# Four of eight residual subtractions moved from VectorE to GpSimd in a routed expert layer

**Trace summary.** One profiled execution on the slowest core, in us unless ns is written; L12 is line 12 of the kernel. 1 busy time (PEld: TensorE's weight loads), 2 busy tenths in 40 slices (PEclk: granted clock), 3 DMA queues, 4 the chain that ended last, 5 costly groups with the idle time before them and its releaser, 6 DMA issues.

```text
span 170.6 us, 3174 instructions
## 1 busy us (share of the span) xinstructions
PE 129.9 (76%) x882; PEld 119.6 (70%) x882; DVE 88.7 (52%) x228; ACT 71.8 (42%) x191; POOL 89.1 (52%) x111
## 2 busy tenths in 40 slices
PE   6899995775759999999999997999998898200000
PEld 6799893674549999999999997988788787100000
DVE  1135997999094364555544454433434334027992
ACT  3127982890022465555555553553543545000000
POOL 3862000008771477777777777777777775400000
PEclk9999999996555899999999999999999999955555
DMA  3999978421330033222322322322223421069994
GB/s 109 308 248 335 289 225 297 159 100 36 103 109 31 31 108 101 76 96 94 116 94 89 125 98 66 115 90 102 97 74 110 85 103 69 0 213 355 375 383 151
DMA packets 20619, 24.59 MB, mean 144 GB/s; under 512 B 2522, under 2 KB 18266, under 8 KB 20604
## 3 DMA queue, kind: packets, MB, share of 16 engines
q1 hardware_dynamic: 12428, 10.63, 20.2%
q0 software_dynamic: 3824, 9.58, 17.9%
q10 hardware_dynamic: 4352, 4.20, 7.1%
HBM read 16.00 MB, written 9.31 MB: 148 GB/s over the span
## 4 chain that ended last, share of the span: by engine, by line
PE 41%; DVE 15%; issue 14%; DMA 13%; POOL 10%; SPq 2%; ACT 2%; DVEq 0%; POOLq 0%; ACTq 0%
PE ps_a L731 14%; PE ps_b L753 10%; POOL xt_sb L335 7%; DMA gu_stage<-y_dram 5%; DMA y_dram<-xt_sb,scatter_idx 5%; PE ps_b L741 4%; PE ps_b L621 4%; PE ps_a L719 3%; DMA x_sb<-x 3%; POOL y_dram L342 3%; PE ps_a L638 2%; DVE w_lo L485 2%; DVE w_lo L480 2%; DVE x_sb L608 2%; DVE cond_diag L253 2%
## 5 line engine op out<-in xcount | busy, mean ns | idle before, releaser
L335 POOL DMA_INDIRECT xt_sb<-z_dram,gather_idx x39 | 40.8, 1046 | 35.3 <-DVE gather_idx L557 23.8
L342 POOL DMA_INDIRECT y_dram<-xt_sb,scatter_idx x39 | 39.3, 1008 | 18.6 <-issue 10.3
L586 DVE TENSOR_TENSOR ht_lo<-ps_b,ht_hi 88x256 fp32r<-88x256 f32 x39 | 16.4, 421 | 37.6 <-ACT ht_hi L420 37.6
L414 ACT ACTIVATE xt_sb<-ps_b 128x256 f32<-128x256 f32 x39 | 15.0, 385 | 29.7 <-DMA y_dram<-xt_sb,scatter_idx 19.9
L731 PE MATMUL ps_a<-w_hi,zt_hi 128*128 x78 | 23.7, 386 | 0.6 <-ACT zt_hi L401 0.6
L753 PE MATMUL ps_b<-w_hi,ht_hi 88*128 x78 | 19.4, 331 | 4.4 <-ACT ht_hi L420 4.0
L408 ACT ACTIVATE xt_sb<-ps_a 128x176 f32<-128x176 f32 x39 | 12.4, 317 | 19.1 <-PE ps_a L731 18.9
L579 DVE TENSOR_TENSOR xt_sb<-ps_a,xt_sb 128x176 f32<-128x176 f32 x39 | 13.2, 337 | 13.4 <-ACT xt_sb L408 13.4
L731 PE MATMUL ps_a<-w_lo,zt_hi 128*128 x78 | 19.9, 337 | 0.0
L731 PE MATMUL ps_a<-w_hi,zt_lo 128*128 x78 | 19.5, 333 | 0.0
L571 DVE TENSOR_TENSOR zt_lo<-ps_a,zt_hi 128x256 fp32r<-128x256 f32 x39 | 16.4, 420 | 5.3 <-ACT zt_hi L401 5.3
(11 more groups left out here) (113 smaller groups left out, 184.6 us busy)
## 6 DMA issues: line engine op xcount, KB each, us to landing
x_sb<-x SPq DMA_DIRECT2D x4, 512.0 KB, 6.0
z_dram<-z_rows SPq DMA_DIRECT2D x4, 512.0 KB, 3.4
gu_stage<-y_dram SPq DMA_DIRECT2D x8, 256.0 KB, 8.0
d_stage<-y_dram ACTq DMA_DIRECT2D x8, 256.0 KB, 8.4
out<-x_sb ACTq DMA_DIRECT2D x8, 256.0 KB, 5.0
gu_stage<-w_gate SPq DMA_DIRECT2D x4, 352.0 KB, 5.6
gu_stage<-w_up SPq DMA_DIRECT2D x4, 352.0 KB, 6.7
d_stage<-w_down SPq DMA_DIRECT2D x4, 352.0 KB
```

The source lines that it names most:

```text
L335: pool.indirect_dma_start(out=z_in[:, t % ZB, :], out_offset=None, in_=z_dram, in_offset=bass.IndirectOffsetOnAxis(ap=gather_idx[:, t:t + ...
L342: pool.indirect_dma_start(out=y_dram, out_offset=bass.IndirectOffsetOnAxis(ap=scatter_idx[:, t:t + 1], axis=0), in_=y_sb[:, t % YB, :], in ...
L414: act.activation(y_sb[:, t % YB, :], y_bank[t % 2], ACT.Copy).then_inc(y_done, 1)
L586: dve.tensor_tensor(ht_lo[0:IH, t % 2, :, :].rearrange("p k s -> p (k s)"), ht_bank[t % 2], ht_hi[0:IH, t % 2, :, :].rearrange("p k s -> p ...
```

**Old kernel.**

| what | value |
|---|---|
| median of three runs | 174.12 us (171.71 to 175.02) |
| the profiled execution, its own time | 172.78 us |
| its span | 170.6 us |
| busy: PE, PEld, DVE, ACT, POOL | 76%, 70%, 52%, 42%, 52% |
| chain of waits, by engine | PE 41%, DVE 15%, issue 14%, DMA 13%, POOL 10% |
| granted TensorE clock, mean | 0.887 of full speed |

**Reference program.**

```python
z = einsum('bct,bcd->bdt', x, cond_weights[token_id])          # 64 x 32 x 256
probs = softmax(einsum('bsh,he->bse', z, Wr))
topk_w, topk_idx = top_k(probs, 2)
topk_w = topk_w / sum(topk_w, axis=-1)
combine = einsum('bsk,bske->bse', topk_w, one_hot(topk_idx, 8))
g = einsum('bsh,ehi->besi', z, Wg)
u = einsum('bsh,ehi->besi', z, Wu)
y = einsum('besi,eih->besh', silu(g) * u, Wd)
out = x + einsum('bse,besh->bsh', combine, y)
```

**Change tried.** GpSimd makes gate/up low pieces 2 and 3 and down low pieces 0 and 1, ahead of its first gather. VectorE keeps gate/up pieces 0 and 1 where they were, and makes down pieces 2 and 3 behind the indices; nothing is left between `zt_low(0)` and tile 0's `gated`. ScalarE copies the first two down pieces to `w_hi` in the middle of its copies of z, instead of after them.

```diff
@@ GpSimd, behind its constants, ahead of gather @@
+            for n in range(2, 2 * KT):
+                pool.wait_ge(gu_hi_done, n + 1)
+                pool.tensor_tensor(gu_table(w_lo, n), gu_staged(n), gu_table(w_hi, n).bitcast(F32),
+                                   ALU.subtract).then_inc(gu_lo_done, 1)
+            for n in range(2):
+                pool.wait_ge(d_hi_done, n + 1)
+                pool.tensor_tensor(d_table(w_lo, n), d_staged(n), d_table(w_hi, n).bitcast(F32),
+                                   ALU.subtract).then_inc(d_lo_done, 1)
@@ ScalarE @@
                 act.activation(z_rows[:, 2 * n:2 * n + 2, :].rearrange("p g h -> p (g h)"), z_bank[n % 4],
                                ACT.Copy).then_inc(z_done, 1)
+                if n == G // 4 - 1:
+                    for m in range(2):
+                        high_parts_down(m)
...
-            for n in range(2 * KT):
+            for n in range(2, 2 * KT):
                 high_parts_down(n)
@@ VectorE @@
             dve.tensor_tensor(scatter_idx[:, :], row_out[:, :], second_off[:, :], ALU.add).then_inc(sidx_done, 1)
 
             for n in range(2, 2 * KT):
-                low_parts_gate_up(n)
-            low_parts_down(0)
+                low_parts_down(n)
...
             zt_low(0)
-            for n in range(1, 2 * KT):
-                low_parts_down(n)
             for t in range(NTILE):
                 gated(t)
```

**Outcome.** Run time went up by 3.2%.

The changed kernel takes 178.79 us (median of 4 runs, 178.40 to 179.31) against 174.07 us for the kernel before (4 runs, 171.71 to 175.02): the ratio is 1.032, with a 95% interval of 1.021 to 1.043. It is slower by 4.7 us, or 3.2%. The profiled execution took 178.66 us, and its span is 176.7 us. A ratio of two kernels leaves disturbed executions out, so that it need not be the ratio of the two medians.

The account below looks back on a forecast made before the run. Bound by VectorE's routing up to the first gather, then by the first tiles and GpSimd's gather and scatter queue. Sum: 174.1 - 1.2 + 9 + 1 = 183 us; predicted 182 us, range 172.5 to 186.

Parts of the forecast that it names:

- what the change takes off the path is small: At tile 0's gating: three down subtractions (3.48 us) held it, TensorE idle 1.48 us; 1.2 us gained.
- the four GpSimd subtractions take about 11 us: In GpSimd's idle 23.75 us before its gathers: bounds 2.3 to 20 us, 11 us taken, ending before the indices would.
- a routing step that reads two SBUF tiles waits: In VectorE's routing: such a step was assumed to wait until GpSimd's running subtraction is over.
- 9 of the 11 us fall on the chain: In VectorE's routing: seven of twelve steps behind 24.41 us read two SBUF tiles, so about 9 us are lost.
- TensorE loses about 1 us to a lower clock: On TensorE, idle longer: it may lose another microsecond to a lower granted clock.
- the sum: Whole kernel: 174.1 - 1.2 + 9 + 1 = 183 us, with 182 us then predicted.
- The rival that the engines run side by side: VectorE and GpSimd unhindered, GpSimd done before the indices, only the gain left: 173 us; within 2% had chance 0.37.

**Why the prediction was right in the main, and where its sum was off.**

The main cause of the measured outcome is this. VectorE's routing is a chain of short steps that sets when the first tile and with it the first scatter can start. Once GpSimd reads SBUF for a subtraction, a VectorE step that has both inputs in SBUF does not end until that subtraction is over. Four subtractions, 11.9 us of GpSimd, gave four such waits, 2.20, 2.52, 2.02 and 1.70 us, together 8.4 us on the critical path, against a gain of 1.1 us. In the first three the waiting step had two inputs in SBUF, and in the fourth it was a copy. With the same work back on VectorE the kernel took 171.83 us, and with GpSimd equally busy but only writing it took 171.39 us, against 173.27 us before and 178.79 us with the change.

- **Predicted: what the change takes off the path is small, 1.2 us at tile 0's gating, where three down subtractions on VectorE held the first tile up.** Right. TensorE's wait there fell from 1.48 to 0.35 us, by 1.13 us. With all subtractions on VectorE in the new order and none on GpSimd the kernel is 1.0% faster than before, interval 0.3 to 1.7%.
- **Predicted: the four GpSimd subtractions take about 11 us and end before the indices would.** Right. They ran from 23.09 to 34.99 us, and the indices of the kernel before came at 37.24 us. One of 1,408 columns took 3.20 us where VectorE takes 1.62 us, and one of 1,024 columns about 2.38 us. The Trainium skill's "GPSIMD Engine Reference", section "Performance versus the Vector engine", gives 4,497 against 2,293 ns for 2,048 columns, a ratio of 1.96. This trace's ratio of 1.98, for 1,408 columns, agrees.
- **Predicted: a routing step that reads two SBUF tiles waits until the running subtraction is over.** Right, and shown three ways: three steps end about 0.15 us behind a subtraction's end, they are 0.29 us again when GpSimd only writes for 11.65 us, and with two GpSimd subtractions in place of four two of the waits are gone. The Trainium skill's "SBUF — State Buffer", section "Who interferes with whom", says that a VectorE instruction with two SBUF inputs contends with GpSimd's reads and not with its writes, and these runs agree on both halves.
- **Predicted: 9 of the 11 us fall on the chain, because seven of twelve steps read two tiles.** The size was near at 8.4 of 11.9 us, but the count behind it doesn't give it, so that in part this was luck. There is one wait for each subtraction, not for each step. From 24.41 us to the counts the trace of before has eleven steps, not twelve, seven of them with two inputs in SBUF. One of the four waiting steps was no two-input step but a copy within SBUF of 16 columns. In the run in which GpSimd only writes, that copy took 0.61 us instead of 0.17 us, and a `tensor_scalar` 0.97 us instead of 0.18 us. The Trainium skill's "SBUF — State Buffer", in the same section, says that a copy and a `tensor_scalar` can contend with GpSimd too, if their operands let them enter a mode that uses two ports, and these rows agree.
- **Predicted: TensorE loses about 1 us to a lower clock.** The dip came, but this term was too large. TensorE idled 10 us, its granted clock was 0.50 from 29 to 36 us, and the z matmuls (the second half of the products that make z) took 6.14 us instead of 3.70 us. The gather index came 1.28 us later than the waits account for. But what holds tile 0 last is not the index, it is TensorE's reading of the tile offsets, and TensorE had idled there: its idle time ahead of the first read fell from 0.99 to 0.09 us. Of the 1.28 us only 0.38 us reached tile 0, and 0.28 us came back as the first `down` ran partly at full clock: 0.1 us in place of 1 us, in one execution of each. With 40 extra matmuls in the 10 us of idle time the first scatter came about 1.4 us earlier than in the changed kernel, but 1.0 us of that lies in the first tiles, which ran at half clock in the kernel before too, and the timed median moved by only 0.45 us, within the runs' spread.
- **Predicted: 182 us from 174.1 us, +8 us. Measured: 178.79 us, +4.7 us.** The step that failed is the sum, which gave 183 us and was put down as 182 us without a reason. At the first scatter it nearly held: 8.4 us of waits, less 1.1 us of gain, and 0.1 us of clock are 7.4 us, and with data that came 0.4 us later in that execution the two traces are 7.8 us apart. The sum carried this to the end undiminished. At the last scatter 7.3 us were left and at the ends of the spans 6.1 us: 1.2 us are how long the reading back and adding took behind the last scatter (23.2 us before, 22.0 us after), in one execution of each. The rest lies in the yardstick. The kernel before had a median of 174.07 us in the 4 runs beside the changed kernel, but 173.27 us in 19 others, against which the loss is 5.5 us. The lower ten of those 19 have a median of 171.8 us, against which it is 7.0 us, while the four runs of the changed kernel lie within 178.40 and 179.31 us.

The rival that the engines run side by side and the time is 173 us is excluded by the four waits. Of the GpSimd work tried here, writing alone came near it, and even that cost the routing 1.2 us through its one-input steps.

**What to carry to other kernels.**

An engine that shows 0% busy in a stretch is not free capacity if its work reads SBUF while the critical engine's steps have both inputs there: here 11.9 us of GpSimd's work cost VectorE 8.4 us. Before moving elementwise work from VectorE to GpSimd, look at which VectorE instructions run at that time. If they are short, dependent and on the critical path, each moved instruction can hold one of them for most of its own length (here 1.70 to 2.52 us for subtractions of 2.38 to 4.05 us). Here the useful half of the change was an order: VectorE's six subtractions, 7.8 us, fitted between the indices and the first tile, for a kernel 1.0% faster.

**What the runs showed of the hardware that was not expected.**

- The wait is booked as VectorE's busy time. VectorE had four instructions less and 3.0 us more of busy time, and the view of waits had nothing to show for 24 to 36 us. What the trace shows in its place is a known instruction with a longer duration (0.29 us becoming 2.49 us).
- It goes both ways. GpSimd's first subtraction took 4.05 us against 3.20 us, as it began while VectorE's subtraction ran for another 1.0 us.
- A copy of 16 columns within SBUF, 0.17 us of work, can be held as long as a large step: its successor started 1.70 us late in the changed kernel.
